# Attention kernel on Trainium2: VectorE's output addition ahead of two reciprocals, and the last chunk's down products, additions and stores by tile of 128 tokens in two PSUM banks

## What was changed

On DVE, `add_outputs()` stands ahead of `recips(22, 0)` and `recips(22, 1)`, and no longer behind them.

The last chunk b is now taken by tile of 128 tokens t. PE computes tile 0 with all three j into columns 256 to 383 of bank 6, then tile 1 with all three j into columns 0 to 127 of bank 2. Each tile raises `down_done`. DVE adds each tile with an instruction of its own, and SP stores each with a transfer of its own (64 KB, 512 bytes of a row for each of the 128 partitions, where it was 1024).

```diff
+        b_last_down = [bank[6][:, CT:CT + P], bank[2][:, 0:P]]
...
-            for m in (CHUNKS, CHUNKS + 1):
-                sp.wait_ge(ffn_added, m + 1)
-                sp.dma_start(chunk(out_d, chunk_of(m)), chunk(xres, chunk_of(m))).then_inc(stored, 16)
-            sp.wait_ge(stored, 16 * CHUNKS)
+            sp.wait_ge(ffn_added, CHUNKS + 1)
+            sp.dma_start(chunk(out_d, 1), chunk(xres, 1)).then_inc(stored, 16)
+            for t in range(TC):
+                sp.wait_ge(ffn_added, CHUNKS + 2 + t)
+                sp.dma_start(out_d[:, t * P:(t + 1) * P], xres[:, t * P:(t + 1) * P]).then_inc(stored, 16)
+            sp.wait_ge(stored, 16 * (1 + TC))
...
             recips(3 * LAST, 1)
+            add_outputs()
             recips(3 * LAST + 1, 0)
             recips(3 * LAST + 1, 1)
-            add_outputs()
             maxima(3 * LAST + 2, 0)
...
-            for m in (a, b):
-                ffn_add(m)
+            ffn_add(a)
+            for t in range(TC):
+                dve.wait_ge(down_done, b + 1 + t)
+                tokens = xres[:, t * P:(t + 1) * P]
+                dve.scalar_tensor_tensor(tokens, b_last_down[t], FFN_SCALE, tokens, ALU.mult, ALU.add).then_inc(ffn_added, 1)
...
-            for j in range(HJ):
-                down(b, j)
+            for t in range(TC):
+                for j in range(HJ):
+                    pe.wait_ge(hidden_ready, HJ * b + j + 1)
+                    last = pe.matmul(b_last_down[t], h_f[:, j, t * P:(t + 1) * P], wdown[:, j * P:(j + 1) * P], start=j == 0, stop=j == HJ - 1)
+                last.then_inc(down_done, 1)
```

## The program it belongs to

```
x = x + 0.5 * ffn(layernorm(x))                 # 8-bit weights, hidden size 384: (silu(x Wg) * (x Wu)) Wd
x = x + attention(layernorm(x))                 # second layernorm inside, with gamma and beta
x = x + 0.5 * ffn(layernorm(x))                 # the same weights again

attention: 16 heads of 64, qkv = xn Wqkv, causal mask, softmax over the keys, out Wo + bo
```

## Baseline

| | |
|---|---|
| device time, median of 3 runs | 104.33 us (104.25 to 104.56) |
| the profiled execution: its device time | 104.29 us |
| its span on the slowest core (core 3) | 102.5 us |
| spans of the other cores | 101.9 to 102.4 us |
| granted TensorE clock, all cores | 0.999 to 1.000 of full speed |
| PE busy | 96.7 us (94%) |
| DVE busy | 79.1 us (77%) |
| ACT busy | 72.9 us (71%) |
| POOL busy | 48.4 us (47%) |

### One profiled run, no edit

How to read it: one execution, slowest core, us unless ns; L and a number is a source line. 1 busy time by engine, 2 the same in 40 slices (tenths; PEclk the granted TensorE clock), 3 DMA queues, 4 the chain that set the end, 5 groups by cost and what they waited for, 6 DMA issues and landing times.

```text
span 102.5 us, 2796 instructions; the slowest of 8 cores (101.9 to 102.5 us)
## 1 busy us (share of the span) xinstructions
PE 96.7 (94%) x1039; PEld 76.2 (74%) x1039; DVE 79.1 (77%) x303; ACT 72.9 (71%) x218; POOL 48.4 (47%) x90
## 2 busy tenths in 40 slices
PE   5989989999999999999999999999999999999990
PEld 2378856542758898898889889879879896877880
DVE  1685585598996899879779978989989979278561
ACT  5336935769969759976976996797697698594430
POOL 5332225569709854920984681194087063522000
DMA  2898970000000000000000000000000000000003
GB/s 59 185 215 115 350 279 0 0 10 3 0 0 0 10 0 0 6 0 0 0 6 3 0 0 6 0 0 0 10 0 0 6 0 0 0 6 0 0 0 106
DMA packets 2318, 3.52 MB, mean 34 GB/s; under 512 B 384, under 2 KB 1408, under 8 KB 2304
## 3 DMA queue, kind: packets, MB, share of 16 engines
q1 hardware_dynamic: 2304, 3.34, 12.6%
HBM read 3.08 MB, written 0.26 MB: 33 GB/s over the span
## 4 chain that ended last, share of the span: by engine, by line
PE 80%; DVE 12%; ACT 3%; issue 1%; POOL 1%; DVEq 0%; ACTq 0%
PE bank L879 16%; PE bank L809 13%; PE bank L838 10%; PE bank L687 5%; PE bank L906 5%; PE bank L699 5%; PE bank L751 4%; PE bank L711 4%; PE bank L786 4%; PE bank L689 4%; PE bank L688 4%; DVE bank L565 3%; ACT prob L374 3%; PE bank L894 2%; PE bank L783 2%; DVE pt L576 2%
## 5 line engine op out<-in xcount | busy, mean ns | idle before, releaser
L296 POOL TENSOR_SCALAR prob<-prob,rrec 128x128 f32<-128x128 f32 (+3 forms) x62 | 32.0, 530 | 29.6 <-DVE rrec L571 27.9
L374 ACT ACTIVATE prob<-bank,negm 128x128 f32<-128x128 f32 (+2 forms) x64 | 33.2, 539 | 7.7 <-DVE negm L565 7.5
L565 DVE CUSTOM_DVE_ANT_0 bank<-bank,mask 128x128 f32<-128x128 f32 (+2 forms) x64 | 29.6, 514 | 0.6 <-PE bank L809 0.6
L879 PE MATMUL bank<-pt,v 128*64 128x128 f32 (+1 forms) x288 | 19.4, 287 | 0.1
L879 PEld LDWEIGHTS bank<-pt,v 128*64 128x64 f32 x288 | 16.1, 137 | 3.8 <-issue 2.6
L381 ACT ACTIVATE pt<-bank 128x384 f32<-128x384 f32 (+1 forms) x24 | 11.9, 536 | 5.0 <-PE bank L838 5.0
L576 DVE COPY pt<-bank 128x384 f32<-128x384 f32 (+1 forms) x24 | 13.3, 597 | 2.3 <-PE bank L838 1.9
L374 ACT ACTIVATION_READ_ACCUMULATOR prob<-bank,negm 128x1 f32 x64 | 13.9, 217 | 0.0
L838 PEld LDWEIGHTS bank<-ident,prob 64*128 64x128 f32 x320 | 10.9, 139 | 2.0 <-ACT prob L374 0.8
L838 PE MATMUL bank<-ident,prob 64*128 64x64 f32 x320 | 12.2, 226 | 0.0
L571 DVE RECIPROCAL rrec<-rsum 128x1 f32<-128x1 f32 (+1 forms) x48 | 7.7, 160 | 2.4 <-ACT prob L374 1.7
(11 more groups left out here) (89 smaller groups left out, 170.7 us busy)
## 6 DMA issues: line engine op xcount, KB each, us to landing
wqk<-w_qk SPq DMA_DIRECT2D x4, 256.0 KB, 7.7
wffn_i<-w_ffn SPq DMA_DIRECT2D x3, 192.0 KB, 4.6
wv<-w_v SPq DMA_DIRECT2D x2, 256.0 KB, 7.1
wo<-w_o SPq DMA_DIRECT2D x1, 512.0 KB, 7.3
xres<-x SPq DMA_DIRECT2D x2, 128.0 KB, 2.2
out<-xres SPq DMA_DIRECT2D x2, 128.0 KB, 1.9
bout<-b_out SPq DMA_DIRECT2D x1, 128.0 KB, 7.2
vec<-vectors SPq DMA_DIRECT2D x1, 1.0 KB, 4.4
```

Source lines behind the costliest of these rows:

```text
L296: last = pool.tensor_scalar(cols, cols, stat(rrec, s, i, h), 1.0, ALU.mult, ALU.mult)
L374: last = act.activation(prob[h][:, s % SLOTS, cols], b_s[s % SLOTS][h][:, cols], ACT.Exp, bias=stat(negm, s, i, h), scale=-1.0, accum_out= ...
L565: last = dve.tensor_tensor_reduce(tile, tile, mask[:, SEQ - P * (q + 1):], scale=-1.0, scalar=-MASKED, op0=ALU.add, op1=ALU.min, accum_out ...
L879: last = pe.matmul(into[half(h), dst], v_sb[:, g, kt, head * DH:(head + 1) * DH], turned.rearrange("p b q -> p (b q)"), start=start and kt ...
```

## Forecast, written ahead of the run

PE is busy 94% of the span, but the prediction followed the chain of work that ended last, not the shares. -0.24 and -0.04 sum to -0.28 us from the 104.33 median: 104.05 us, range 103.80 to 104.38.

## Measured

Run time stayed within half a per cent, down by 0.32%.

The changed kernel is a little faster: 104.03 us (median of 16 runs, 103.89 to 104.30) against 104.39 us for the kernel before in the same session (16 runs). The ratio is 0.9968, with a 95% interval from 0.9960 to 0.9977, so the gain is 0.33 us (0.24 to 0.42). The forecast was a gain of 0.28 us, to 104.05 us, within a range of 103.80 to 104.38.

What follows compares the result with a forecast made beforehand.

Steps and rivals of the forecast that it cites:

- The addition lies in idle time: On DVE, the moved 0.70 us addition fits idle time between reciprocals, from about 83.24, without making POOL wait.
- PE gains 0.24 at its load of `xres`: PE's weight load for residual(1) comes at 84.82 instead of 85.06, no longer waiting for DVE's addition: 0.24 us.
- ACT gains 0.24 at the exponential of step 23: Maxima on DVE start 0.49 us earlier, so ACT's exponential starts at 85.44, not 85.68; 0.14 to 0.24 us.
- Both arrive at the last transposes 0.24 earlier: At step 23's transposes, PE and POOL's second head both come some 0.24 us earlier, neither taking the other's gain.
- Part 2: Tail by tiles: last store issued 0.12 us later but 0.16 us shorter, -0.04 us, bounds -0.07 and +0.12.
- The smaller store saves 0.16: At the end, a 64 KB last store instead of 128 KB saves 0.16 us, bounds nothing and 0.19 us.
- Tile 0's addition and store don't touch it: Tile 0's addition on DVE and SP's 0.35 us issue are over before the last store is issued.
- part 1: The addition moved up on DVE: everything from step 23's transposes on comes 0.24 us earlier, bounds -0.14 and -0.29.
- B: Rival: the smaller store gains more than its bytes, or PE waits less; gain 0.43 us, 103.90 us; chance 0.20.
- C: Rival: 512-byte packets cost what 1 KB ones do and ACT uses only 0.14; 104.31 us, no change; chance 0.22.
- E: Rival: the moved addition does nothing because POOL or ACT comes last anyway; no chance of its own.
- D: Rival: a store starts only when the one before has landed, so the kernel is slower, 104.8 us; chance 0.06.

Runs made afterwards that it cites:

- e10: e1 with a spare 128x512 addition on DVE ahead of the maxima of step 23; ratio to the kernel before 1.0038.
- e12: e1 with PE's residual(1) also waiting for the first maxima of step 23; ratio to the kernel before 1.0007.
- e1: Kernel before with only add_outputs() moved up, tail as before; ratio to the kernel before 0.9986.
- e2: Changed kernel with the addition put back behind the reciprocals, so only the tail is changed; ratio to the kernel before 0.9995.
- e4: Changed kernel with PE's last products ordered by part of h_f, not by tile, still two stores by SP; ratio to the kernel before 0.9974.
- e3: Changed kernel with the last chunk stored by one 128 KB transfer behind the second addition; ratio to the kernel before 0.9997.
- e13: The same kernel as e9, run again beside the changed kernel on one chip; ratio to the kernel before 0.9958.
- e8: Changed kernel with the edits of e3 and e4 together: order by part, one 128 KB store; ratio to the kernel before 0.9966.
- e9: Changed kernel with e4's order on PE and tile 0's store issued by ACT, tile 1's by SP; ratio to the kernel before 0.9972.

## Review

### Why the prediction held, step by step

**The addition lies in idle time.** Right. It starts at 83.26 (83.24 was forecast), and POOL was not held up: its four instructions for steps 21 and 22 still take 2.48 us from the first start to the last end.

**PE gains 0.24 at its load of `xres`.** It gains 0.21. The change from transposes to this load takes 0.07 us (84.81 to 84.88), about the 0.06 assumed. The rest is 0.02 by which the transposes themselves start later (84.19 - 84.11 against 84.14 - 84.08).

**ACT gains 0.24 at the exponential of step 23.** It gains 0.22 (1.60 to 1.38 us behind its copy). The overlap of ACT's instructions was read rightly from the pair at 86.50.

**Both arrive at the last transposes 0.24 earlier.** This step missed on PE's side. I had checked only that the values don't wait for `pt` after the change. Before, they did. These are the weight loads of the kernel before, core 3:

```profile
86.20 0.52 PEld L894 LDWEIGHTS bank<-wo,o 128*128 128x128 f32 x4
86.94 1.54 PEld L879 LDWEIGHTS bank<-pt,v 128*64 128x64 f32 x28 [0.22 <-issue]
```

PE's load for the values started at 86.94, 0.22 us behind the end of the loads for the outputs (86.72), and 0.11 behind the end of DVE's copy (86.14 + 0.69 = 86.83). In the changed kernel that gap is 0.12 (86.03 + 0.52 = 86.55 to 86.67):

```profile
86.03 0.52 PEld L900 LDWEIGHTS bank<-wo,o 128*128 128x128 f32 x4
86.67 1.51 PEld L885 LDWEIGHTS bank<-pt,v 128*64 128x64 f32 x28
```

e10 confirms what the rows suggest: there PE's load follows DVE's copy by the same 0.11 us (87.43 to 87.54). So 0.10 of those 0.22 us were a wait for `pt`, which the timeline shows only as "issue", and it went away too. PE arrives 0.33 us earlier (from 88.65 - 84.08 = 4.57 to 88.35 - 84.11 = 4.24), but POOL only 0.25 (88.91 - 84.08 = 4.83 to 88.69 - 84.11 = 4.58). POOL decides, here as in every run: the transposes end 0.24 earlier. The sum came out right because the chain through ACT and POOL moved by the 0.24 forecast. The reason given, that PE's own 0.24 arrives there beside it and "neither takes the other's gain", was wrong. PE's early residual counts only in so far as ACT's copy of `pt` no longer has to wait for the transposes behind it (e12).

**Part 2: PE waits 0.27, the last addition takes 0.28 instead of 0.42, the last store is issued 0.12 later.** Right. The additions take 0.29 each. The last one ends 0.13 later in the changed kernel than in e1, and 0.13 later in e2 than before. e4 removed the wait and got 0.26 back. On cores 1 and 7 the issue came later still, as told below.

**The smaller store saves 0.16.** Right for the changed kernel: 0.14 to 0.18 from issue to landing (e3). The landing itself was forecast at 1.75 us and came at 1.55 to 1.66. The base of 1.9 was that of core 3, near the upper end of the 1.72 to 1.91 in the kernel before, whose median is 1.74. By the Trainium skill (DMA: Bandwidth & Descriptors, Anatomy of one DMA — SWDGE (gpsimd) path) the half that is gone would be an estimated 0.15, by a fit for GpSimd's path. The 0.14 to 0.18 on SP's path agree with it. The 1.79 us of e13 do not: they are no less than for a store of 128 KB.

**"Tile 0's addition and store don't touch it."** Not quite. SP's issue of tile 0's store took more than the 0.35 assumed, 0.47 to 0.70 us over the eight cores. In the timeline of SP on core 0 of the changed kernel and on core 1:

```profile
99.37 0.54 SPq L238 DMA_DIRECT2D out<-xres  x1
```

```profile
99.46 0.70 SPq L238 DMA_DIRECT2D out<-xres  x1
```

On core 0 it is over at 99.91, before the second addition ends at 100.01. On core 1 it lasts to 100.16, and the addition was done at 100.10, so the last store is issued at 100.20, 0.07 us later than it could be. Core 7 shows the same, and the other six cores no delay. That cost little here, since PE's wait keeps the tiles 0.67 us apart. It became the limit as soon as e4 took that wait away.

**Sum and rivals.** Points: -0.24 for part 1 (e1) and, at the end of the span, -0.01 (changed against e1) to -0.05 (e2 against before) for part 2, against -0.24 and -0.04 forecast. The runs say 0.33 (0.24 to 0.42), with which both the 0.28 forecast and the 0.29 of the points agree. B did not happen, though its sign, a landing well under 1.7, is there: against the 1.74 of the kernel before, the store gains its bytes and no more. C did not happen either: 64 KB do fly faster here, and their packets take little more than half the time. E is half true: POOL comes last, but 0.24 us earlier. D is excluded. On core 1 the first store, issued at 98.92, lands after 2.1 us, at 101.0. In the stretches of the last 2 us (busy shares of the engines, clock, DMA share, GB/s), the second one's packets, which begin at 100.61, run well ahead of that:

```profile
100.70:100.80 0.10, 0.00 (x0) 0.00 (x0) 0.00 (x0) 0.00 (x0) 0.00 (x0) 1.00 0.87 261
...
101.00:101.10 0.10, 0.00 (x0) 0.00 (x0) 0.00 (x0) 0.00 (x0) 0.00 (x0) 1.00 0.07 15
...
101.20:101.30 0.10, 0.00 (x0) 0.00 (x0) 0.00 (x0) 0.00 (x0) 0.00 (x0) 1.00 0.87 261
```

By the points, then, nearly the whole gain is the one moved line; the ratios of e1 and e2 are too wide to tell. The tail, with edits on three engines, is worth a few hundredths: a wait of 0.27 us on one side, a smaller addition (0.13) and a smaller store (about 0.16) on the other.

### What to carry to other kernels

An instruction whose data are ready belongs into the idle time ahead of one that waits. To price the move, follow every chain that it frees to where they meet again, and count the last arrival there. The meeting place need not be the engine that one looks at: here PE's early start counted only through a copy on ACT. Also look for waits that a profile shows as a gap of the sequencer, by comparing the gap with an ordinary one. When the last product is split by tile so that the end is finer, look at which operand comes last: with the reduction inside the tile, the first tile wants the last operand early. And when a last store is cut in two, look at how far apart the halves are issued: 0.67 us apart the cut gained. Closer together, the issue of the first held up that of the second (e4) or the second landed later (e13), and one undivided store (e8) did better than e4 and as well as e13.

### What the runs showed of the hardware

- SP's issue of a store does not always take the same time. The first store's takes 0.35 us on every core of every run. Tile 0's, 0.19 us behind the end of that one, takes 0.47 to 0.70 us in the changed kernel and 0.34 to 0.53 in e2. In e4, 0.37 us behind, it takes 0.34 to 0.43. An issue that follows within 0.05 us of another takes 0.43 (the last one of e4 on all cores). So the distance is not all that sets it, and what does is not shown.
- Two queues issue in parallel. In e9 ACT's issue from 99.48 to 99.85 and SP's from 99.70 overlap. SP's takes 0.34 us, as it does alone, and ACT's 0.37 (no run has ACT's alone).
- A store of 64 KB lands 1.22 us behind the end of its issue, whether the issue takes 0.34 us (changed kernel, 1.56 in all) or 0.43 (e4, 1.65 in all). With the other 64 KB issued by ACT 0.22 us ahead, it is 1.34 us (e9) and 1.45 us (e13).
- A 128 x 512 addition with both inputs in SBUF took DVE 1.01 us beside POOL's multiplications (e10; no run has it without them), and those took 2.91 us instead of 2.48 for the same four. The whole difference lies in the one that ran beside the addition: 1.02 us instead of 0.59. The addition that reads one input from PSUM took 0.67 to 0.70 us in the same place and left POOL's 2.48 as they were.
